# Grouped attention stage: two-part values stationary, two-part probabilities of four heads moving, loads per key head

## The diff under test

Weighing is turned around and done once per key head, for the four query heads that share it. The seven blocks of a key head's values are split into a high and a low fp32r part and are stationary; the transposed probabilities of the four heads, split the same way, move together as 512 columns, in three matmuls per block (high by high, high by low, low by high). The result comes out transposed, so ScalarE copies it to SBUF, TensorE transposes it back per head, and VectorE adds it; this runs up to two key heads behind the scores. ScalarE writes the high parts of probabilities and values, VectorE subtracts for the low parts, two instructions of each per head for the probabilities. Keys come per key head in three buffers, values per key head in two. In the sweep that writes the keys, the parts of one key head now lie side by side.

```diff
-            return key_parts[:, :].rearrange("p (q s h j) -> p q s h j", q=4, s=2, h=heads)[:, :, s]
+            return key_parts[:, :].rearrange("p (q h s j) -> p q h s j", q=4, s=2, h=heads)[:, :, :, s]
...
+QUAD = HEADS // KVH
+QUADS = GROUPS * KVH
+KEY_SLOTS = 3
+def load_grouped_keys(core, sp, keysT, n):
+    source = core.grouped_keys[n // KVH].rearrange("p (n h w) -> h p n w", n=BLOCKS_OF, h=KVH)[n % KVH]
+    sp.dma_start(keysT[:, n % KEY_SLOTS].rearrange("p n s i -> p n (s i)"), source).then_inc(
+        core.grouped_keys_landed[n % KEY_SLOTS], 16)
+def load_grouped_mask(core, sp, mask, g):
+    sp.dma_start(mask[g % 2][:, :], core.dram["score_mask"][g]).then_inc(core.grouped_mask_landed[g % 2], 16)
+def load_grouped_values(core, sp, values, n):
+    g, kh = n // KVH, n % KVH
+    sp.dma_start(values[:, n % 2], core.grouped_values[g * PER:(g + 1) * PER].rearrange("k p n -> p k n")[
+        :, :, kh * P:(kh + 1) * P]).then_inc(core.grouped_values_landed[n % 2], 16)
+def grouped_stage(core, ready, q_parts, keysT, values, value_parts, mask, acc, total):
     nc, c, ps = core.nc, core, core.psum
...
+    LAST = QUADS * QUAD - 1
+    with core.scratch(probs0=[P, 2, TILE], probs1=[P, 2, TILE], probsT=[P, 2, 2, PER, QUAD, P], outT=[P, QUAD, P],
                       top=[P, HEADS], neg0=[P, HEADS], neg1=[P, HEADS], decay0=[P, HEADS], decay1=[P, HEADS],
                       part0=[P, HEADS], part1=[P, HEADS]) as (
...
+        probs0, probs1, probsT, outT, top, neg0, neg1, decay0, decay1, part0, part1,
     ), core.stage() as block:
...
+        probs, neg, decay, part = [probs0, probs1], [neg0, neg1], [decay0, decay1], [part0, part1]
+        def place(n):
+            g, h = n // HEADS, n % HEADS
+            return g % 2, h, n // QUAD
         @block.sync
         def _(sp):
             after(sp, *ready)
...
+            for q in range(QUADS):
+                if q + 2 < QUADS:
+                    sp.wait_ge(c.sem("values_low"), q + 1)
+                    load_grouped_values(core, sp, values, q + 2)
+                if q + KEY_SLOTS < QUADS:
+                    sp.wait_ge(c.sem("scores_ready"), QUAD * q + QUAD)
+                    load_grouped_keys(core, sp, keysT, q + KEY_SLOTS)
+                if q % KVH == KVH - 1 and q // KVH + 2 < GROUPS:
+                    sp.wait_ge(c.sem("scores_masked"), QUAD * q + (QUAD + 2))
+                    load_grouped_mask(core, sp, mask, q // KVH + 2)
         @block.tensor
         def _(pe):
             after(pe, *ready)
...
+            def score(n):
+                b, h, q = place(n)
+                if n % QUAD == 0:
+                    pe.wait_ge(core.grouped_keys_landed[q % KEY_SLOTS], 16 * (q // KEY_SLOTS + 1))
+                pe.wait_ge(c.sem("scores_masked"), n + 1)
                 for t in range(2):
                     at = slice(t * BLOCKS_OF // 2, (t + 1) * BLOCKS_OF // 2)
...
+                    last = matmul_parts(nc, ps[2 * (n % 2) + t][:, 0:TILE], [q_parts[:, s, h, :] for s in range(2)],
+                                        [keysT[:, q % KEY_SLOTS, at, s, :] for s in range(2)], True, True)
                 last.then_inc(c.sem("scores_ready"), 1)
...
+            def transpose_probs(n):
+                pe.wait_ge(c.sem("probs_ready"), n + 1)
+                pe.wait_ge(c.sem("probsT_low"), 2 * n + 2)
+                flat = probs[n % 2][:, :, :].rearrange("p a n -> p (a n)")
                 for k in range(PER):
                     last = nc.tensor.transpose(ps[4 + k // 4][:, (k % 4) * P:(k % 4 + 1) * P],
                                                flat[:, k * P:(k + 1) * P], core.ident)
                 last.then_inc(c.sem("probs_transposed"), 1)
...
+            def weigh(q, i):
+                if i == 0:
+                    pe.wait_ge(c.sem("values_low"), q + 1)
+                    pe.wait_ge(c.sem("probsT_low"), 2 * QUAD * (q + 1) + 2)
+                    wait_count(pe, c.sem("outT_ready"), q)
+                for k in range(2 * i, min(2 * i + 2, PER)):
+                    last = matmul_parts(nc, ps[6], [value_parts[:, q % 2, s, k, :] for s in range(2)],
+                                        [probsT[:, q % 2, s, k, :, :].rearrange("p j t -> p (j t)") for s in range(2)],
+                                        k == 0, k == PER - 1)
+                if i == QUAD - 1:
+                    last.then_inc(c.sem("out_ready"), 1)
+            def transpose_out(q):
+                pe.wait_ge(c.sem("outT_ready"), q + 1)
+                wait_count(pe, c.sem("out_added"), QUAD * q)
+                for j in range(QUAD):
+                    last = nc.tensor.transpose(ps[7][:, j * P:(j + 1) * P], outT[:, j, :], core.ident)
+                last.then_inc(c.sem("out_turned"), 1)
+            score(0)
+            for n in range(LAST + 1):
+                q, i = n // QUAD, n % QUAD
+                if n < LAST:
+                    score(n + 1)
+                transpose_probs(n)
+                if q >= 1:
+                    weigh(q - 1, i)
+                if q >= 2 and i == 1:
+                    transpose_out(q - 2)
+            transpose_out(QUADS - 2)
+            for i in range(QUAD):
+                weigh(QUADS - 1, i)
+            transpose_out(QUADS - 1)
         @block.vector
         def _(dve):
             after(dve, *ready)
...
+            def mask_scores(n):
+                b, h, q = place(n)
+                g = n // HEADS
                 if h == 0:
...
+                    dve.wait_ge(core.grouped_mask_landed[b], 16 * (g // 2 + 1))
+                dve.wait_ge(c.sem("scores_ready"), n + 1)
+                dve.wait_ge(c.sem("probs_transposed"), n + 1)
                 dve.sem_inc(c.sem("masking_started"), 1)
                 nc.vector.tensor_tensor_reduce(
...
+                    out=probs[n % 2][:, :, :], in0=core.banks[:, 2 * (n % 2):2 * (n % 2) + 2, 0:TILE],
                     in1=mask[b][:, :].rearrange("p (a n) -> p a n", a=2), scale=1.0, scalar=-3e38, op0=ALU.add,
                     op1=ALU.max, accum_out=top[:, h:h + 1]).then_inc(c.sem("scores_masked"), 1)
...
+                dve.wait_ge(c.sem("scores_masked"), n + 3)
                 nc.vector.scalar_tensor_tensor(out=neg[b][:, h:h + 1], in0=top[:, h:h + 1], scalar=-1.0,
                                                in1=neg[1 - b][:, h:h + 1], op0=ALU.mult, op1=ALU.min).then_inc(
                     c.sem("max_ready"), 1)
...
+            def lows(n):
+                q, j = n // QUAD, n % QUAD
+                for i in range(2):
+                    dve.wait_ge(c.sem("probsT_high"), 2 * n + i + 1)
+                    at = slice(4 * i, 4 + (PER - 4) * i)
+                    nc.vector.tensor_tensor(short(probsT[:, q % 2, 1, at, j, :]), ps[4 + i].rearrange(
+                        "p (k t) -> p k t", t=P)[:, 0:at.stop - at.start, :], probsT[:, q % 2, 0, at, j, :],
+                        ALU.subtract).then_inc(c.sem("probsT_low"), 1)
+            def split_values(q):
+                dve.wait_ge(c.sem("values_high"), q + 1)
+                nc.vector.tensor_tensor(short(value_parts[:, q % 2, 1]), values[:, q % 2], value_parts[:, q % 2, 0],
+                                        ALU.subtract).then_inc(c.sem("values_low"), 1)
+            def add_out(q, js):
+                dve.wait_ge(c.sem("out_turned"), q + 1)
+                for j in js:
+                    n = QUAD * q + j
+                    b, h, _ = place(n)
+                    dve.wait_ge(c.sem("decays_ready"), n + 1)
+                    nc.vector.scalar_tensor_tensor(out=acc[:, h, :], in0=acc[:, h, :], scalar=decay[b][:, h:h + 1],
+                                                   in1=ps[7][:, j * P:(j + 1) * P], op0=ALU.mult,
+                                                   op1=ALU.add).then_inc(c.sem("out_added"), 1)
+            def add_total(g):
+                b = g % 2
+                dve.wait_ge(c.sem("decays_ready"), g * HEADS + HEADS)
                 nc.vector.tensor_tensor(total, total, decay[b][:, :], ALU.mult).then_inc(c.sem("totalled"), 1)
                 dve.wait_ge(c.sem("totalled"), g * 2 + 1)
                 nc.vector.tensor_tensor(total, total, part[b][:, :], ALU.add).then_inc(c.sem("totalled"), 1)
                 dve.wait_ge(c.sem("totalled"), g * 2 + 2)
...
+            ADDS = ((), (0,), (1,), (2, 3))
             dve.sem_inc(c.sem("scores_masked"), 2)
             dve.sem_inc(c.sem("probs_transposed"), 2)
...
+            dve.sem_inc(c.sem("probsT_low"), 2)
             nc.vector.memset(neg[1][:, :], 3e38)
             nc.vector.memset(total, 0.0).then_inc(c.sem("cleared"), 1)
             dve.wait_ge(c.sem("cleared"), 1)
...
+            mask_scores(0)
+            for n in range(LAST + 1):
+                q, i = n // QUAD, n % QUAD
+                if n < LAST:
+                    mask_scores(n + 1)
+                lows(n)
+                if q >= 2:
+                    add_out(q - 2, ADDS[i])
+                if i == 0:
```

(121 more changed lines are left out.)

## The program it belongs to

```python
def _L2_xattn_ref(hidden_states, encoder_hidden_states, attention_mask, Wq, bq, Wk, bk, Wv, bv, Wo, qn_w, kn_w):
    ...
    k = jnp.repeat(k, GROUPS, axis=1)
    v = jnp.repeat(v, GROUPS, axis=1)
    q = _rmsnorm(q, qn_w)
    k = _rmsnorm(k, kn_w)
    scale = 1.0 / np.sqrt(HD).astype(np.float32)
    scores = jnp.einsum('bhsd,bhed->bhse', q, k) * scale
    scores = scores + attention_mask[:, None, :, :]
    probs = jax.nn.softmax(scores.astype(jnp.float32), axis=-1).astype(q.dtype)
    out = jnp.einsum('bhse,bhed->bhsd', probs, v)
    out = out.transpose(0, 2, 1, 3).reshape(b, s, NH * HD)
    return out @ Wo
```

## Baseline

| what | us |
|---|---|
| time, median of 3 runs (3234.42 to 3234.79) | 3234.69 |
| the profiled execution's own time | 3229.55 |
| its span | 3227.7 |
| TensorE matmul busy in it (95%) | 3062.8 |
| VectorE busy in it (63%) | 2028.2 |
| ScalarE busy in it (48%) | 1559.1 |
| mask and maximum of one head, VectorE, L1609, mean | 1.092 |
| copy of four transposed blocks out of PSUM, VectorE, L1623, mean | 0.692 |
| copy of three transposed blocks, ScalarE, L1680, mean | 0.457 |
| decay of one head, ScalarE, L1670, mean | 0.295 |
| adding a head's output, VectorE, L1628, mean | 0.347 |
| copy of 128x512 out of PSUM in the sweep, ScalarE, L1080, mean | 0.582 |
| subtraction 128x512, SBUF to SBUF, VectorE, L907, mean | 0.650 |

### One profiled run, no edit

How to read it: one execution, slowest core, us unless ns; L and a number is a source line. 1 busy time by engine, 2 the same in 40 slices (tenths; PEclk the granted TensorE clock), 3 DMA queues, 4 the chain that set the end, 5 groups by cost and what they waited for, 6 DMA issues and landing times. The chain is left out here.

```text
span 3227.7 us, 60602 instructions
## 1 busy us (share of the span) xinstructions
PE 3062.8 (95%) x21921; PEld 2540.5 (79%) x21921; DVE 2028.2 (63%) x3312; ACT 1559.1 (48%) x2797; POOL 823.6 (26%) x322
## 2 busy tenths in 40 slices
PE   7999999998899999999799999999998799999988
PEld 5888888877588888888479999999996378888744
DVE  4677677672488787787566666666664265555251
ACT  3445445442344444444234444444443189999422
POOL 3778788780133333343200000000000000000000
PEclk9999999998899999999899999999999899999999
DMA  6555555544666666665553232231302677777653
GB/s 261 184 198 191 184 200 190 185 172 166 218 195 183 180 198 175 186 190 169 169 212 143 75 136 88 86 138 75 146 4 99 211 163 187 187 186 187 203 183 134
DMA packets 233442, 535.72 MB, mean 166 GB/s; under 512 B 25504, under 2 KB 77728, under 8 KB 218592
## 3 DMA queue, kind: packets, MB, share of 16 engines
q1 hardware_dynamic: 233312, 533.99, 52.5%
HBM read 377.88 MB, written 156.01 MB: 165 GB/s over the span
## 5 line engine op out<-in xcount | busy, mean ns | idle before, releaser
L889 POOL TENSOR_TENSOR rnorm<-sumsq,minus_half 128x32 f32<-128x32 f32 (+1 forms) x196 | 675.4, 3457 | 182.1 <-DVE sumsq L946 171.7
L92 PE MATMUL banks<-w,col_parts 128*128 128x512 f32 x1568 | 612.7, 391 | 0.0
L94 PE MATMUL banks<-w,col_parts 128*128 128x512 f32 x1568 | 610.7, 389 | 0.0
L93 PE MATMUL banks<-w,col_parts 128*128 128x512 f32 x1568 | 610.4, 389 | 0.0
L266 POOL TENSOR_TENSOR norm_rstd<-norm_spread,minus_half 128x1 f32<-128x1 f32 x15 | 8.3, 555 | 1694.1 <-DVE norm_spread L246 1622.6
L2203 ACT ACTIVATE probs<-banks 128x1024 f32<-128x1024 f32 x392 | 400.2, 1026 | 22.8 <-PE banks L2132 3.1
L1570 PEld LDWEIGHTS banks<-values,probsT 128*128 128x128 f32 x3136 | 369.6, 191 | 28.5 <-issue 4.7
L1570 PE MATMUL banks<-values,probsT 128*128 128x128 f32 x3136 | 387.5, 275 | 2.0 <-DVE probsT L1623 1.8
L2182 DVE CAST keysT<-turned 64x2048 fp32r<-64x2048 f32 x196 | 239.3, 1221 | 176.6 <-PE banks L2146 173.5
L1609 DVE CUSTOM_DVE_ANT_0 probs<-banks,mask 128x896 f32<-128x896 f32 x224 | 244.5, 1092 | 165.6 <-PE banks L94 163.2
L94 PEld LDWEIGHTS banks<-w,col_parts 128*128 128x128 f32 x1568 | 294.3, 188 | 61.7
(11 more groups left out here) (394 smaller groups left out, 4904.6 us busy)
## 6 DMA issues: line engine op xcount, KB each, us to landing
weight_ring<-in_weights SPq DMA_DIRECT2D x98, 1024.0 KB, 4.9
rows<-in_ctx_rows SPq DMA_DIRECT2D x196, 256.0 KB, 3.2
narrow_keys<-turned SPq DMA_DIRECT2D x98, 512.0 KB, 2.9
grouped_keys<-turned SPq DMA_DIRECT2D x392, 128.0 KB, 2.1
keysT<-grouped_keys SPq DMA_DIRECT2D x14, 3584.0 KB, 12.2
turned<-narrow_keys SPq DMA_DIRECT2D x196, 256.0 KB, 4.0
raw_cols<-in_ctxT_chunks SPq DMA_DIRECT2D x194, 256.0 KB, 3.3
narrow_values<-values SPq DMA_DIRECT2D x98, 272.0 KB, 2.1
```

Of the source, the lines that this page charges most:

```text
L92: nc.tensor.matmul(out, short(sh), short(mh), start=start, stop=False)
L93: nc.tensor.matmul(out, short(sh), short(ml), start=False, stop=False)
L94: return nc.tensor.matmul(out, short(sl), short(mh), start=False, stop=stop)
L889: nc.gpsimd.tensor_tensor(rnorm[p][:, :], sumsq[p][:, :], core.minus_half[:, 0:heads], ALU.pow).then_inc(c.sem("rnorm_ready"), 1)
```

## On the chip

Change in run time: +4.7%.

The changed kernel takes 3385.62 us (median; 3385.47 to 3388.65) against 3234.56 of the kernel before: the ratio is 1.0474, interval 1.0457 to 1.0491, so 151 us are lost. The forecast was 3246 us, 3205 to 3290. The sweep that writes the keys is unchanged: its last store of keys starts at 1561.9 us against 1562.7. The time is lost in the grouped stage, whose transposes ran from 1644 to 2444 us and now run from 1645 to 2592.

The account below looks back on a forecast made before the run. TensorE set the pace and would need 13.4 us per four heads, but waits at the split would make it about 14.4 against 14.3: 6 us lost over 56 key heads, about 5 at the stage's end, giving 3246 us, range 3205 to 3290.

Parts of the forecast that it names:

- TensorE's saving: Grouped stage: weighing as 21 matmuls takes 5.0 us, not 6.24; output transposes add 0.4; four heads need 13.4 us, from 14.3.
- the forecast's fast case: Grouped stage: the split's waits fit into slack, TensorE stays full at 13.4 us, 50 go, 5 return: 3190 us; faster 0.34.
- The prices of the new helpers: ScalarE and VectorE: highs 0.58 and 0.46 us, lows 0.68 and about 0.55, value splits about 1.0 and 1.05.
- The estimate of VectorE's load: Grouped stage: VectorE's load rises to some 3.2 us per head, near TensorE's.
- VectorE's split waits for ScalarE's: Once per key head: VectorE's split of values waits for ScalarE's split, which stands behind the exponential.
- the forecast's chain: Once per key head: mask (1.09 us) behind VectorE's split comes late, delays one exponential over a microsecond, and TensorE waits.
- The loss at the split that was forecast: Grouped stage: the late mask makes four heads about 14.4 us against 14.3, 6 us lost over 56 key heads.
- The end of the stage: End of the grouped stage: it no longer overlaps its last weighing, costing about 5 us more.
- The key loads: Loads of keys per key head: runs of 256 bytes should keep up, with 14 us for each.

## Looking back

### Why the prediction was wrong

The main cause of the loss is a wait that does no work: on the first head of each key head VectorE calls the function that adds outputs with an empty list, and the function waits for the four output transposes before it looks at the list. With that call left out on those heads, and nothing else changed, the kernel took 3222.8 us instead of 3385.6, 10 us under the kernel before it on the same chip.

- **TensorE's saving** (21 matmuls of 512 columns at 0.24 us, four heads from 14.3 to 13.4): the price was right, the saving came in part. Successive matmuls start 0.23 us apart. With the empty call gone and VectorE's split moved two heads later, four heads took 13.87 us on average and the kernel 3209.4, 23 us under the kernel before, where the forecast's fast case had 45. TensorE's weight loads for the transposes still waited for the exponential there, 0.7 us per key head (29.3 us in 43 waits over 600 us).
- **The prices of the new helpers**: right. The lows took 0.69 and 0.55 us (0.68 and 0.55 forecast), the split of values 1.09 on VectorE (1.05) and 0.94 on ScalarE (1.0). The estimate of VectorE's load, 3.2 us per head, was high: 635.6 us over 224 heads is 2.84.
- **The step that failed: "VectorE's split waits for ScalarE's".** That is the split's own wait; the call ahead of it on VectorE, with its empty list and its wait for the output transposes, is no step of the forecast. In the changed kernel ScalarE's split ended at 2002.26 us and VectorE's began at 2004.50, after the output transposes. From there the forecast's chain (late mask, late exponential, idle TensorE) ran as described, but from a start 2.2 us later: TensorE stood still for 2.31 us in each of the 54 key heads that have the wait. The call's removal gave back 163 us. Of these 114 (163 less the 49 below) are the waiting, 2.1 us for each of the 54.
- **What followed was not in the forecast**: after about every second gap, 29 of the 54, TensorE's granted clock was low (0.50 where it was read), and the period 17.8 us instead of 16.2. With matmuls of zeros put into the gap and every wait kept, the kernel took 3337.1 us: 49 us of the loss were the clock's, near the 46 that 29 longer periods make, at 1.6 us each.
- **The loss at the split that was forecast is real, but smaller.** It was said to delay the exponential by over a microsecond and to raise four heads to 14.4 us. With the empty call gone, the exponential does wait 1.0 us, but TensorE has work for most of that time (its weight loads behind it wait 0.5 us at most); four heads took 14.05 us, and moving the split gained 0.18 us per key head. So even apart from the missed wait, the sum had the wrong sign: the kernel won 10 us, where 11 were forecast as lost. That the changed kernel came out slower, as forecast, was luck: the loss that the forecast rested on would not have made it so.
- **The end of the stage** was said to cost 5 us. From the last transposes of probabilities to the first matmul of the next part it took 6.8 us before and 13.9 after: 7 us.
- **The key loads** in runs of 256 bytes held nothing up: 896 KB landed in 6.3 us (median) where a key head takes over 13, and TensorE's waits in the stage name none for them. The Trainium skill's page "DMA: Bandwidth & Descriptors", section "Specifications", gives 512 bytes as the least transfer for full rate. No run here shows what short runs cost: these loads landed at 142 KB per us, the values of the same kernel, 448 KB in runs of 512 bytes, at 128 (3.5 us), and the kernel before's 3,584 KB of keys in long rows at 294 (12.2 us), so size and length of run are not told apart.

### What to carry to other kernels

Read each wait where the engine meets it, in the order of its instructions, with the loop's first and emptiest iteration in mind: a helper that waits before it tests its list waits for nothing useful, and all that stands behind it on that engine waits too. A wait's price is what it delays on the engine that sets the pace, plus what that engine's clock loses after the gap. When a trace shows an engine released by a result that the released instruction does not read, look at the code between it and its predecessor for a wait that can go.

### What the runs showed of the hardware

Equal gaps did not have equal costs. After idle gaps of 2.31 and 2.32 us TensorE's granted clock was 0.50 (1.2 GHz) in one key head and 1.00 (2.4 GHz) in the next; the seven transposes after the gap spread over 1.76 us at the lower level and 0.98 at the higher. They were slow behind 29 of 54 such gaps, mostly alternately, and each slow case made its period some 1.6 us longer. With matmuls of zeros in the gaps the granted clock over the stage was 1.00. With gaps of 1.49 us in each key head, from the split moved and the wait kept, the granted clock over the stage was 1.00. The Trainium skill's page "TensorE: Matmul & The Clock Gate", section "Part 1: The HAM clock gate", has a table of two states of this clock, 1.2 and 2.4 GHz, and says that the lower is the default and that activity releases it. The 0.50 and 1.00 in the trace agree with the two states, and the clock that stayed at 1.00 with the gaps filled agrees with what it says of activity.
